# One block for loads, weights, edge tables and the first norm of a graph network

### What is the reference?

```python
h = relu(layernorm(x))
x = x + h @ W_self.T + b_self + (segment_sum(h[src], dst) / max(deg, 1)) @ W_neigh.T
h = relu(layernorm(x))
for W, al, ar, b in layers:                  # twice
    z = (h @ W).reshape(n, 4, 64)
    e = leaky_relu((z * al).sum(-1)[src] + (z * ar).sum(-1)[dst], 0.2)
    alpha = segment_softmax(e, dst)
    h = elu(segment_sum(z[src] * alpha, dst) + h + b)
out = x + h
```

### What was edited?

The five blocks become one. The loads of x start first, into a ring of four halves that lies in the gather buffers; the norm's result is written over its input and stored from there. VectorE's order is: norm of halves 0 and 1, edge arithmetic, halves 2 and 3, copies of the transposed tables, halves 4 and 5, weights, halves 6 and 7, the row chain, halves 8 to 13. The destinations are loaded as whole rows, their two neighbours as single columns; the last edge of each quad is taken from the loaded rows. A penalty row holds its two extra columns in SBUF already. The norm loops are unrolled. Semaphores of a stage are taken by position from one shared list, and one clear of that list is added behind the block.

```diff
-        s_pad = sem("s_pad")
+        s_pad = stage_sem("pad")
...
-                rows = bass.AP(tensor=dst.tensor, offset=CE - 1, ap=[[CE, whole - 1], [1, CE + 2]])
-                sp.dma_start(d_i[1:whole, :], rows).then_inc(s_eload, 16)
...
-                    sp.dma_start(d_last[0:whole, :], bass.AP(tensor=dst.tensor, offset=QE - 1,
-                                                             ap=[[CE, whole], [QE, QUADS]])).then_inc(s_eload, 16)
...
+                        sp.dma_start(d_i[1:whole, 0:1], bass.AP(tensor=dst.tensor, offset=CE - 1,
+                                                                ap=[[CE, whole - 1], [1, 1]])).then_inc(s_eload, 16)
+                        sp.dma_start(d_i[0:whole, CE + 1:CE + 2], bass.AP(tensor=dst.tensor, offset=CE,
+                                                                          ap=[[CE, whole], [1, 1]])).then_inc(s_eload, 16)
+                        sp.dma_start(d_most, dst[EDGES - 1:EDGES].unsqueeze(0).broadcast_to([NCH, 1])).then_inc(s_eload, 16)
+                    sp.dma_start(d_i[0:whole, 1:CE + 1], dst[0:whole * CE].rearrange("(c e) -> c e", e=CE)).then_inc(s_eload, 16)
...
-                    sp.dma_start(pen_rows[:, h, :, 0:P], pv).then_inc(s_estore, 16)
-                        for col in (P, P + 1):
-                            sp.dma_start(pen_rows[:, h, :, col:col + 1],
-                                         pen_f[:, P:CE + 1:P].unsqueeze(2)).then_inc(s_estore, 16)
...
+                        sp.dma_start(pen_rows[:, h, :, :], pen_f).then_inc(s_pen, 16)
...
+                for i in range(4):
+                    x_load(i)
+                edge_loads()
+                weight_loads()
+                between = {1: frame_stores, 2: frame_loads, 4: pen_stores, 8: record_store}
+                for i in range(HALVES):
+                    sp.wait_ge(s_relu, HALF * i + HALF)
+                    sp.dma_start(half_of(h0_tab, i), ring[:, i % 4, :, :]).then_inc(s_h0[i % 4], 16)
+                    if 1 <= i and i + 3 < HALVES:
+                        sp.wait_ge(s_h0[(i - 1) % 4], 16 * ((i - 1) // 4) + 16)
+                        x_load(i + 3)
+                    if i in between:
+                        between[i]()
...
+                half_stats(0)
+                half_stats(1)
...
+                then(V.tensor_tensor(d_last, d_i[:, QE:CE + 1:QE], d_most.broadcast_to([NCH, QUADS]), ALU.min))
...
-                V.tensor_scalar(pen_f, start_f, NEG, None, ALU.mult)
+                V.tensor_scalar(pen_f[:, :, 0:P], start_f[:, 0:CE].rearrange("c (t p) -> c t p", p=P), NEG, None, ALU.mult)
+                V.tensor_scalar(pen_f[:, :, P:P + 2], start_f[:, P:CE + 1:P].unsqueeze(2).broadcast_to([NCH, CT, 2]),
+                                NEG, None, ALU.mult)
...
+        clear_stage_sems()
```

More of the change, by code:

```diff
@@ L99, in sem, with next_stage @@
             return ctx.enter_context(nc.semaphore(name))
-        shared = {}
+        shared, taken = [], {}
         def stage_sem(name):
-            if name not in shared:
-                shared[name] = sem(name)
-            return shared[name]
+            if name not in taken:
+                if len(taken) == len(shared):
+                    shared.append(sem(f"stage{len(taken)}_{name}"))
+                taken[name] = shared[len(taken)]
+            return taken[name]
+        def next_stage():
+            taken.clear()
         def clear_stage_sems():
@@ L112, in _ @@
                 def _(sp):
-                    for handle in shared.values():
+                    for handle in shared:
                         sp.sem_clear(handle)
@@ L266, in gnn_kernel @@
         start_f = edge_buf(CE + 1)
-        pen_f = edge_buf(CE + 1)
+        pen_f = edge_buf(CT * (P + 2)).rearrange("c (t p) -> c t p", p=P + 2)
+        d_most = edge_buf(1, I32)
         ch_f = edge_buf(2 * CT)
@@ L292, in gnn_kernel @@
-        lane_i = in_b[:, 1, 0, 0:P].bitcast(I32)
-        lane_ci = in_b[:, 1, 1, 0:1].bitcast(I32)
-        cap_i = in_b[0:1, 1, 2, 0:NCH].bitcast(I32)
+        s_pad = stage_sem("pad")
+        s_eload = stage_sem("eload")
+        s_ev = stage_sem("ev")
+        s_estore = stage_sem("estore")
+        s_masks = stage_sem("masks")
+        s_wload = stage_sem("wload")
+        s_wzero = stage_sem("wzero")
+        s_ident = stage_sem("ident")
+        s_mk = stage_sem("mk")
+        s_wt = stage_sem("wt")
@@ new lines, in gnn_kernel @@
+        s_wc = stage_sem("wc")
+        s_wv = stage_sem("wv")
+        s_e2 = stage_sem("e2")
+        s_eT = stage_sem("eT")
+        s_sT = stage_sem("sT")
+        s_dT = stage_sem("dT")
+        s_sp = stage_sem("sp")
+        s_src = stage_sem("src")
+        s_side = stage_sem("side")
+        s_row = stage_sem("row")
+        s_pen = stage_sem("pen")
+        s_x = [stage_sem(f"xload{i}") for i in range(4)]
+        s_h0 = [stage_sem(f"h0out{i}") for i in range(4)]
+        s_xz = stage_sem("xz")
@@ new lines, in gnn_kernel @@
+        s_bn = stage_sem("bn")
+        s_agg = stage_sem("agg")
+        s_std = stage_sem("std")
+        s_rs = stage_sem("rs")
+        s_relu = stage_sem("relu")
+        WLOADS = 7 + 4 * HEADS
+        EDGE_STEPS = 8
+        HALVES = 2 * NG
+        ring = flat[:, 0:4 * H].rearrange("p (s t d) -> p s t d", s=4, t=HALF)
+        raw = [hot[:, i * 2 * D:(i + 1) * 2 * D].rearrange("p (c d) -> p c d", c=2) for i in range(2)]
+        wT = hot[:, 4 * D:6 * D].rearrange("p (c d) -> p c d", c=2)
@@ new lines, in gnn_kernel @@
+        lane_i = hot[:, 6 * D:6 * D + P].bitcast(I32)
+        lane_ci = hot[:, 6 * D + P:6 * D + P + 1].bitcast(I32)
+        cap_i = hot[0:1, 6 * D + P + 1:6 * D + P + 1 + NCH].bitcast(I32)
+        turn_b = hot[:, 7 * D:7 * D + NCH * QUADS]
+        turn_bf = hot[:, 7 * D + NCH * QUADS:7 * D + 2 * NCH * QUADS]
+        jobs = [("T", raw[0], wsT), ("T", raw[1], wnT), ("Z", wz[0], 0), ("Z", wz[1], 1)]
+        rec_stage = flat[:, 4 * H:4 * H + (NCH + 1) * REC].rearrange("p (c w) -> p c w", w=REC)
@@ new lines, in gnn_kernel, with half_load @@
+        rec_stage_i = flat[:, 4 * H:4 * H + (NCH + 1) * REC].bitcast(I32).rearrange("p (c w) -> p c w", w=REC)
+        def half_load(sp, tab, buf, g, half, done, rows_limit):
+            if rows_limit:
+                full = (NT - HALF) * P
+                n = (HALF - 1) * P
+                sp.dma_start(buf[:, half, 0:HALF - 1, :],
+                             tab[full:full + n, :].rearrange("(t p) d -> p t d", p=P)).then_inc(done, 16)
+                sp.dma_start(buf[0:LAST_ROWS, half, HALF - 1, :], tab[full + n:NODES, :]).then_inc(done, 16)
+            else:
+                v = tab[bass.ds((g * 2 + half) * HALF * P, HALF * P), :]
+                sp.dma_start(buf[:, half, :, :], v.rearrange("(t p) d -> p t d", p=P)).then_inc(done, 16)
@@ L295, in gnn_kernel, with store_rows @@
+        def store_rows(tab, g, half):
+            return tab[bass.ds((g * 2 + half) * HALF * P, HALF * P), :].rearrange("(t p) d -> p t d", p=P)
         with nc.Block() as block:
@@ L307, in _ @@
                 pool.wait_ge(s_masks, 2)
-                pool.tensor_copy(lane_col[:, :], lane_ci)
+                pool.tensor_copy(lane_col[:, :], lane_ci).then_inc(s_ident, 1)
                 pool.affine_select(out=ident[:, :], in_=ident[:, :], compare_op=ALU.not_equal, fill=1.0,
[L310 to L322, removed]
+                                   base=0, pattern=[[-1, P]], channel_multiplier=1).then_inc(s_ident, 1)
@@ L324, in _ @@
+                pool.tensor_copy(lanes[:, :], lane_i).then_inc(s_ident, 1)
+                pool.wait_ge(s_ev, EDGE_STEPS + 2)
+                pool.wait_ge(s_eT, 2 * CT + 1)
+                pool.wait_ge(s_estore, 48)
+                pool.wait_ge(s_pen, 16 * HEADS)
+                pool.memset(accf, 0.0).then_inc(s_xz, 1)
             @block.sync
             def _(sp):
[L326 to L343, removed]
@@ L345, in _ @@
-                sp.wait_ge(s_pad, 4)
-                rows = bass.AP(tensor=dst.tensor, offset=CE - 1, ap=[[CE, whole - 1], [1, CE + 2]])
-                sp.dma_start(d_i[1:whole, :], rows).then_inc(s_eload, 16)
[L348 to L351, removed]
@@ L361, in _ @@
[L361 to L393, removed]
@@ new lines, in half_of, with x_load @@
+                def half_of(tab, i):
+                    return tab[i * HALF * P:(i + 1) * HALF * P, :].rearrange("(t p) d -> p t d", p=P)
+                def x_load(i):
+                    to, done = ring[:, i % 4, :, :], s_x[i % 4]
+                    if i < HALVES - 1:
+                        sp.dma_start(to, half_of(x, i)).then_inc(done, 16)
+                    else:
+                        n = (HALF - 1) * P
+                        sp.dma_start(to[:, 0:HALF - 1, :], x[i * HALF * P:i * HALF * P + n, :]
+                                     .rearrange("(t p) d -> p t d", p=P)).then_inc(done, 16)
```

(282 more changed lines are left out.)

5 lines of the change are left out of this document (removed).

### What does the profiler show before the change?

How to read it: one execution, slowest core, us unless ns; L and a number is a source line. 1 busy time by engine, 2 the same in 40 slices (tenths; PEclk the granted TensorE clock), 3 DMA queues, 4 the chain that set the end, 5 groups by cost and what they waited for, 6 DMA issues and landing times. The chain is left out here.

```text
span 6682.6 us, 112156 instructions
## 1 busy us (share of the span) xinstructions
PE 5019.4 (75%) x24393; PEld 3827.3 (57%) x24393; DVE 4130.0 (62%) x12467; ACT 3510.1 (53%) x9248; POOL 4651.8 (70%) x4747
## 2 busy tenths in 40 slices
PE   1277777777777688888888888676888888888886
PEld 0165665566566466666666666544666666666664
DVE  3344444444444266666666666686888888888887
ACT  0555555555555355555555555344655555555553
POOL 1377777777777477777777777524777777777774
PEclk9988888888888689999999989887999999999988
DMA  5655655555565444444444444344555555555554
GB/s 84 191 175 177 178 176 176 178 179 174 177 180 176 110 110 110 110 110 110 110 109 110 110 109 110 88 161 125 147 146 148 146 145 145 145 146 145 146 145 111
DMA packets 628679, 940.30 MB, mean 141 GB/s; under 512 B 178437, under 2 KB 477700, under 8 KB 628230
## 3 DMA queue, kind: packets, MB, share of 16 engines
q0 software_dynamic: 225792, 629.71, 34.6%
q1 hardware_dynamic: 402631, 308.23, 15.1%
HBM read 775.04 MB, written 162.45 MB: 140 GB/s over the span
## 5 line engine op out<-in xcount | busy, mean ns | idle before, releaser
L1080 POOL DMA_INDIRECT slots<-z_tab,rec x3136 | 3056.5, 975 | 963.1 <-issue 945.2
L1240 PE MATMUL pair<-slots,onehot 128*128 128x260 f32 (+1 forms) x9408 | 2761.1, 439 | 704.5 <-DMA slots<-h_tab,rec 649.4
L1240 PEld LDWEIGHTS pair<-slots,onehot 128*128 128x128 f32 x9408 | 1911.7, 214 | 1125.3 <-issue 829.9
L1113 ACT ACTIVATE onehot<-lanes,rec 128x128 f32<-128x128 f32 x4704 | 1498.5, 389 | 1837.4 <-PE pair L1240 1823.9
L1080 POOL DMA_INDIRECT slots<-h_tab,rec x1568 | 1499.5, 956 | 481.3 <-issue 470.3
L1413 DVE SCALAR_TENSOR_TENSOR acc<-pair,rec,acc 128x260 f32 (+1 forms) x2352 | 1032.4, 479 | 716.8 <-PE pair L1240 677.2
L1525 DVE TENSOR_TENSOR slots<-slots,ps_w 128x1040 f32<-128x1040 f32 x784 | 941.5, 1222 | 159.1 <-PE ps_w L1313 151.8
L1116 ACT ACTIVATE onehot<-onehot,one_c 128x512 f32<-128x512 f32 x1176 | 848.7, 722 | 38.2
L1286 PE MATMUL ps_x<-w_self_neigh,er_x 128*64 128x128 f32 x6272 | 843.6, 284 | 11.0 <-ACT w_self_neigh L1125 11.0
L1286 PEld LDWEIGHTS ps_x<-w_self_neigh,er_x 128*64 128x64 f32 x6272 | 698.2, 141 | 123.7 <-issue 75.1
L1456 DVE COPY soft<-slots 128x64 f32<-128x64 f32 x196 | 44.2, 225 | 565.3 <-DMA slots<-z_tab,rec 565.1
(11 more groups left out here) (228 smaller groups left out, 5212.8 us busy)
## 6 DMA issues: line engine op xcount, KB each, us to landing
slots<-z_tab,rec POOLq DMA_INDIRECT x3136
z_tab<-node_z SPq DMA_DIRECT2D x198, 132.0 KB
node_in<-hin_tab SPq DMA_DIRECT2D x200, 128.0 KB
node_lhs<-x_tab SPq DMA_DIRECT2D x200, 128.0 KB
out<-wz SPq DMA_DIRECT2D x199, 128.0 KB
node_in<-x_tab SPq DMA_DIRECT2D x198, 128.0 KB
x_tab<-node_in SPq DMA_DIRECT2D x198, 128.0 KB
hin_tab<-er_x SPq DMA_DIRECT2D x198, 128.0 KB
```

The source lines that it names most:

```text
L1080: pool.indirect_dma_start(slots[:, k, t, 0:width], None, table, bass.IndirectOffsetOnAxis(ap=rec[:, c, t:t + 1], axis=0),).then_inc(s["row ...
L1113: nc.scalar.activation(onehot[:, b, t, :], lanes[:, :], ACT.Abs, bias=rec_f[:, c, col:col + 1]).then_inc(s["wz0"], 1)
L1240: last = T.matmul(banks[(QUADS * c + q) % BANKS][:, 0:cols_in], onehot[:, b, t, :], slots[:, k, q * QT + t, 0:cols_in], start=(t == 0), st ...
```

### How fast was the old version?

| | us |
|---|---|
| time, median of 3 runs | 6679.63 (6676.58 to 6682.05) |
| the profiled execution's own time | 6684.44 |
| its span in the profile | 6682.6 |
| PE busy | 5019.4 (75%) |
| POOL busy | 4651.8 (70%) |
| DVE busy | 4130.0 (62%) |
| ACT busy | 3510.1 (53%) |

### Faster or slower?

Run time stayed within half a per cent, down by 0.48%.

| | before | after |
|---|---|---|
| median, us | 6679.63 | 6644.63 (6642.28 to 6654.37, 5 runs) |
| ratio, 95% interval | 1 | 0.9952 (0.9941 to 0.9962) |
| span of the profiled execution, us | 6682.6 | 6642.8 |
| first instruction of the SAGE aggregation, us | 257.7 | 230.5 |

The kernel is 35 us faster, and the forecast was 88 us. The opening is 27.2 us shorter (257.7 less 230.5) where 88 were expected. The two profiled executions differ by 39.8 us, as the one of the kernel before lay 4.8 us above its median. The other 12.6 us of that difference lie in small pieces behind the opening, such as 5 us behind the last attention layer, and were not tested.

What follows compares the result with a forecast made beforehand. The prediction took the DMA to bound the opening: 137 us of transfers, 25 of holes and about 8 more start the aggregation at about 170 instead of 257.7 us, 88 us less, so 6592 us, range 6562 to 6622.

Steps and rivals of the forecast that it cites:

- the column stores: In the opening, single-column penalty stores holding the DMA at 0.95 for 78 GB/s; their data were to go out in long rows.
- edges and weights: DMA term of the merged opening: loading the edge tables and weights was put at about 10 us.
- single-element loads: Loads in the opening, taken to be behind the 24.18 us transfer issue, which the change was said to remove.
- the sum: Opening's DMA terms: x loads and stores 100 us, penalty rows about 12, record store 14.7, edges and weights about 10: 137.
- holes: In the opening, 25 us more because in-order VectorE work holds back norm halves and a ring of four can't cover each.
- the forecast's 258 GB/s: DMA rate of the best stretch in the profile before, at which 25.7 MB of x loads and stores take 100 us.
- start and end: In the opening, start, last store, barrier and clear of semaphores were to add about 8 us.
- The forecast's case for a slower kernel: Merged opening overlaps nothing, norm halves also waiting for the edge chain: opening about 265 us, kernel 6687 us; chance slower 0.02.

### Why was the prediction wrong?

The measured 6644.63 us lie above the forecast range of 6562 to 6622, though the direction was right. The opening, up to the start of the SAGE aggregation, ended at 230.5 us; the forecast was about 170, and the kernel before had 257.7. So merging the blocks and removing the column stores did shorten it, by 27.2 us, and two costs that the forecast did not see kept it from more.

- **The main cause: a load of 97 edge rows ran on one DMA engine, and the change put a second such load there.** The forecast counted edges and weights as about 10 us of DMA at full rate. In the changed kernel the destinations and the sources are each loaded as 97 rows at once. From 20 to 40 us the mean share of the sixteen DMA engines was 0.06 at 27 GB/s, as much as one engine fully busy gives, in packets of 8 KB, and VectorE's edge arithmetic could start only at 77.5 us. With the destination load alone split in 96 rows and one row, the kernel took 6613.77 us and the edge arithmetic started at 50.3 us; with both loads split, 6589.49 us and 22.7 us. So 55.1 us of the opening were in this. The destinations' 27.2 us are new with the change, as the kernel before loaded them as 96 rows and one; the sources' 27.9 us were a load that both kernels make in the same way. The Trainium skill, in "DMA: Bandwidth & Descriptors" under "Why a DMA increments its semaphore by 16 and not by 1", states that a transfer is spread over the largest number of engines, up to 16, that divides the slowest dimension (other than 1) on both sides. By that rule 97 rows get one engine and 96 rows sixteen. This case's trace agrees, with the share of 0.06 for 97 rows at once, and with 194 packets of 8 KB in the 9 us from 13 to 22 us, at 235 GB/s, when both loads were split.
- **The step that failed first was the reading of the profile before.** There one issue of the SyncE queue took 24.18 us, and from 20 to 40 us the DMA engines had a mean share of 0.06 and every compute engine was idle. The forecast laid both to single-element loads that the change removes. The 27 GB/s beside that share spoke against it: from 20 to 50 us the kernel before moved 0.78 MB in 153 packets, and 95 of them, of 8 KB each, are nearly all of these bytes. It was the load of 97 source rows, which the change kept, and to which it added a second of the kind. In the run with the destinations split the single-element loads of last edges were gone and the sources were still 97 rows at once: the edge arithmetic still waited until 50.3 us.
- **GpSimd's clear of the accumulator was left out of the sum.** VectorE works through its instructions in one order, and the forecast allowed 25 us for holes from that, sized from the rows before: edge arithmetic 16, copies of the transposed tables 14, weights 11, row chain (short arithmetic on rows of 98 values) 11. These sizes held (16.6, 13.6, 10.2 and 9.9 in the changed trace, each from its first to its last VectorE instruction). But in the new order the clear, 21.77 us, begins when the penalty rows are stored, 0.14 us ahead of a cast of 0.36 us, and the cast took 21.84. With the clear moved behind the row chain alone the cast took 0.36 us, the aggregation started 21.8 us earlier and the kernel took 6620.99 us. Before the change the same clear ran beside norm statistics, and seven of them took 2.38 us there as elsewhere. The Trainium skill, in "SBUF — State Buffer" under "Who interferes with whom", states that copies, casts and tensor-scalar operations of VectorE can run in two-port modes, which contend with GpSimd for a shared port pair, and that the one that issues first has the pair for its whole instruction while the other waits. The trace agrees in the order and the ends: a cast that began 0.41 us into the clear took 21.57 us, one that began 0.11 us ahead of it kept its 0.36, and the two comparisons behind that one ended only after the clear. That these instructions ran in such a mode is not shown by a run.
- **The rest of the sum came out 16 us too high.** With both costs taken away (both loads split and the clear moved) the aggregation starts at 154.2 us, 16 us before the forecast's 170, and the kernel takes 6562.79 us, 82 us less than the changed kernel. The two costs, 76.3 us together, less those 16 us, make the 60 us by which the opening ended later than forecast. The bytes held: that run moved 34.77 MB in its opening, 135 us at the forecast's 258 GB/s, and so some 19 us are left for holes, start and end, where the forecast had 25 and 8. The DMA share was 0.80 over this opening and 0.52 over that of the changed kernel, so there the DMA did not bound the stage as the forecast said; that it does without the two costs is likely but was not tested. Of the 103.5 us between the kernel before and that run, 27.9 come from the split of the source rows, which is no part of the change. The rest is the removal of the column stores and the overlap together; no run tells them apart.
- **The way to be slower did not come about.** The forecast's case for a slower kernel was that every norm half waits for the store of the one before. VectorE waited only 20.8 us in all for halves of x, and the opening ended at 230.5 us, not at the 265 of that case.

### What carries over to other kernels?

Read the DMA share together with the rate and the packet sizes: here a share near one sixteenth at 27 GB/s, in packets of 8 KB, was one engine's worth of work, and the row count of the transfer was to be looked at, not its element size. When work is reordered, look at what a long GpSimd operation will now stand beside; the statistics of a norm did not mind it, a cast and a comparison of 392 columns did. The two costs stood on one in-order chain and added up (76.3 us together, 55.1 and 21.8 alone), so each had to be found before the overlap paid in full.

### What did the runs show of the hardware?

- A load of 97 rows of 8 KB ran at 26 to 27 GB/s, a DMA share of 0.06, which is about 29 us for its 0.79 MB (worked out from that rate). As 96 rows and one row, the edge arithmetic started 27.2 us earlier for the first load so split and 27.55 for the second.
- The issuing queue stood behind two such loads: the issue of a 5.2 KB load behind them took 28.82 us, and the 23 loads of weights, biases and attention columns behind that one waited. With both loads split no issue of the edge loads took over 3.7 us.
- The GpSimd clear of 26,000 columns held a cast of 0.36 us for 21.84 us, and in another run, where the cast started 0.11 us ahead of the clear and kept its 0.36 us, two comparisons of 0.76 us for 22.22 us. Norm statistics beside the same clear kept their 2.38 us for seven.
